# Graph network kernel: edge bias accumulated in PSUM by TensorE, first row selectors and last group's values placed elsewhere

**Profiler page.** How to read it: one execution, slowest core, us unless ns; L and a number is a source line. 1 busy time by engine, 2 the same in 40 slices (tenths; PEclk the granted TensorE clock), 3 DMA queues, 4 the chain that set the end, 5 groups by cost and what they waited for, 6 DMA issues and landing times.

```text
span 1477.2 us, 20075 instructions
## 1 busy us (share of the span) xinstructions
PE 1262.5 (85%) x4723; PEld 684.2 (46%) x4723; DVE 1032.4 (70%) x1733; ACT 736.0 (50%) x2492; POOL 670.1 (45%) x737
## 2 busy tenths in 40 slices
PE   2699666644477899999999999899999999998997
PEld 1445222211132466666666666644444444444443
DVE  7625799955689999999999999859321145115066
ACT  2204566544555699999999999922100100101010
POOL 2777777777130688878888888300000000000030
PEclk7799799987799999999999999999999999999999
DMA  9712000000030799999999999740101002000001
GB/s 323 229 66 104 7 13 13 7 8 8 8 132 1 263 339 322 356 337 336 335 350 350 334 349 343 264 154 29 57 0 57 0 0 72 0 0 0 0 15 43
DMA packets 92900, 207.77 MB, mean 141 GB/s; under 512 B 28042, under 2 KB 37386, under 8 KB 92554
## 3 DMA queue, kind: packets, MB, share of 16 engines
q0 software_dynamic: 49088, 151.41, 28.3%
q1 hardware_dynamic: 43722, 55.34, 12.3%
HBM read 191.24 MB, written 15.45 MB: 140 GB/s over the span
## 4 chain that ended last, share of the span: by engine, by line
PE 47%; DVE 18%; POOL 17%; issue 12%; ACT 2%; DMA 1%; SPq 1%; DVEq 1%; POOLq 0%; ACTq 0%
POOL records L435 17%; PE ps L1410 11%; PE ps L1340 7%; DVE score L913 6%; PE ps L1319 6%; PE ps L1385 4%; PE ps L1425 4%; PE ps L1423 4%; PE ps L1399 4%; DVE PR L908 3%; PE ps L1374 2%; PE ps L1437 2%; PE ps L1435 2%; DVE ACC L929 2%; DVE PV L936 1%
## 5 line engine op out<-in xcount | busy, mean ns | idle before, releaser
L435 POOL DMA_INDIRECT records<-PV,row_i x256 | 266.1, 1040 | 106.9 <-issue 106.6
L495 POOL TENSOR_TENSOR Xw<-Xw,VECw 128x512 f32<-128x512 f32 x8 | 11.4, 1457 | 480.8 <-PE ps L1425 480.8
L1319 PE MATMUL ps<-W,ohT 128*128 x852 | 198.8, 384 | 22.5 <-DVE PR L908 16.9
L456 POOL DMA_INDIRECT KV<-kv_table,dst_i x140 | 136.7, 977 | 77.2 <-PE ps L1302 37.8
L1410 PE MATMUL ps<-CT,Xw 128*128 128x512 f32 x384 | 168.2, 600 | 2.3 <-DVE Xw L792 2.3
L913 DVE TENSOR_REDUCE score<-PR 128x32 f32<-128x2048 f32 x71 | 161.5, 2275 | 0.0
L1319 PEld LDWEIGHTS ps<-W,ohT 128*128 128x128 bf16 x852 | 83.4, 98 | 109.3 <-issue 31.9
L509 ACT ACTIVATE std<-var_e 128x1 f32<-128x1 f32 (+2 forms) x35 | 7.1, 204 | 253.5 <-DVE var_e L770 253.5
L570 ACT ACTIVATE TR<-iota_c,recs 128x128 bf16<-128x128 int16 x284 | 90.7, 390 | 79.6 <-DMA recs<-records 61.9
L1269 PE MATMUL ps<-W,oh_b 128*128 128x512 bf16 x280 | 71.9, 403 | 64.0 <-DVE W L876 64.0
L1410 PEld LDWEIGHTS ps<-CT,Xw 128*128 128x128 f32 x384 | 74.0, 193 | 95.6 <-issue 92.3
(11 more groups left out here) (237 smaller groups left out, 2357.4 us busy)
## 6 DMA issues: line engine op xcount, KB each, us to landing
inv_degree<-codes SPq DMA_DIRECT2D x71, 128.0 KB, 6.3
W<-weights_t SPq DMA_DIRECT2D x6, 1024.0 KB, 6.6
kv_table<-PR SPq DMA_DIRECT2D x8, 516.0 KB, 2.9
Xw<-in_x SPq DMA_DIRECT2D x2, 2048.0 KB, 9.4
records<-PV,row_i POOLq DMA_INDIRECT x256
weights_t<-ACC SPq DMA_DIRECT2D x3, 1024.0 KB, 5.0
weights_t<-KV SPq DMA_DIRECT2D x3, 1024.0 KB, 5.7
KV<-kv_table,dst_i POOLq DMA_INDIRECT x140, 7.1
```

Source lines behind the costliest of these rows:

```text
L435: nc.gpsimd.indirect_dma_start(out=records[:, :], out_offset=bass.IndirectOffsetOnAxis(ap=row_i[:, t:t + 1], axis=0), in_=rec_src[:, t, :] ...
L456: nc.gpsimd.indirect_dma_start(out=kvr[g % NGATHER][:, j, :], out_offset=None, in_=kv_table[:, :], in_offset=bass.IndirectOffsetOnAxis(ap= ...
L1319: last = mm(ps[:, j, :], ohT[:, g % 2, j, :], Qs[:, s, at, :], start=s == 0, stop=s == 2)
```

**Starting point.**

- median of 3 runs: 1477.86 us (1475.6 to 1478.76)
- profiled execution, own time: 1479.08 us
- its span: 1477.2 us
- busy over the span: TensorE, VectorE, ScalarE, GpSimd: 85%, 70%, 50%, 45%
- attention loop, first to last score reduction: 492.1 to 953.0 us
- busy from 650 to 700 us: TensorE, VectorE, ScalarE, GpSimd: 48.20, 49.43, 49.47, 40.13 of 50 us
- DMA busy share and rate in that stretch: 0.94, 330 GB/s

**Reference program.**

```python
q = (z @ Wq + bq).reshape(L, H, D)      # L=1024, H=8, D=64
k = (z @ Wk + bk).reshape(L, H, D)
v = (z @ Wv + bv).reshape(L, H, D)
scores = einsum('ehd,ehd->eh', q[row], k[col]) * D**-0.5 + bias   # E=32768 edges
m = segment_max(scores, row)
p = exp(scores - m[row])
ssum = segment_sum(p, row)
out = segment_sum((p / ssum[row])[:, :, None] * v[col], row)
```

**Patch.** The bias tile is added to the expanded shift by a matmul with the fp32 identity, which begins the accumulation in PSUM; the shift is now stored with a minus sign, and VectorE's separate bias add is gone. VectorE scales seven heads of the first tile instead of six. In the last group VectorE scales tiles 0 and 1 whole and ScalarE tiles 2 and 3. The row selectors of groups 0 and 1 are made after block 4 of the maxima instead of after the last even head.

```diff
-DVE_HEADS = 6
+DVE_HEADS = 7
...
+        def dve_heads(g, j):
+
+            if g == NG - 1:
+                return H if j < 2 else 0
+            return DVE_HEADS if j == 0 else 0
+
+        def act_tiles(g, j):
+
+            return g * GT + (j + 1) - (2 if g == NG - 1 else 0)
...
                 for j in range(GT):
-                    for h in range(0 if j else DVE_HEADS, H):
+                    if dve_heads(g, j) == H:
+                        continue
+                    for h in range(dve_heads(g, j), H):
...
                 vec.tensor_reduce(score[:, g % 2, :], prod_h, AX.X, ALU.add).then_inc(summed, 1)
                 dve.wait_ge(summed, g + 1)
-                by_tile = score[:, g % 2, :].rearrange("p (j h) -> p j h", j=GT)
-                vec.tensor_tensor(by_tile, by_tile, recs[:, g * GT:(g + 1) * GT, 2:RW], ALU.add).then_inc(biased, 1)
-                dve.wait_ge(biased, g + 1)
                 dve.wait_ge(shift_got, g + 1)
-                vec.tensor_tensor(zsc[:, g % 2, :], score[:, g % 2, :], shift_ps, ALU.subtract).then_inc(z_made, 1)
+                vec.tensor_tensor(zsc[:, g % 2, :], score[:, g % 2, :], shift_ps, ALU.add).then_inc(z_made, 1)
...
-                w = DVE_HEADS * DV
-                vec.tensor_tensor(pv[g % 2][:, 0, 0:w].rearrange("p (h d) -> p h d", d=DV),
-                                  kvr[g % NGATHER][:, 0, C:C + w].rearrange("p (h d) -> p h d", d=DV),
-                                  prob[:, g % 2, 0, 0:DVE_HEADS].unsqueeze(2).to_broadcast([P, DVE_HEADS, DV]),
-                                  ALU.mult).then_inc(pv_made, 1)
+                tiles = [j for j in range(GT) if dve_heads(g, j)]
+                for j in tiles:
+                    n = dve_heads(g, j)
+                    last = vec.tensor_tensor(pv[g % 2][:, j, 0:n * DV].rearrange("p (h d) -> p h d", d=DV),
+                                             kvr[g % NGATHER][:, j, C:C + n * DV].rearrange("p (h d) -> p h d", d=DV),
+                                             prob[:, g % 2, j, 0:n].unsqueeze(2).to_broadcast([P, n, DV]), ALU.mult)
+                last.then_inc(pv_made, 1)
...
                 if b:
                     odd_heads(b - 1)
+                if b == NB // 2:
+                    row_selectors(0)
+                    row_selectors(1)
             dve.wait_ge(even_max, NB * H // 2)
-            row_selectors(0)
-            row_selectors(1)
             odd_heads(NB - 1)
...
-            vec.tensor_tensor(shift[:, :, :], cmax[:, :, :], bmax_all[:, :].unsqueeze(1).to_broadcast([P, NB, H]),
-                              ALU.add).then_inc(shift_ready, 1)
+            vec.scalar_tensor_tensor(shift[:, :, :], cmax[:, :, :], -1.0,
+                                     bmax_all[:, :].unsqueeze(1).to_broadcast([P, NB, H]),
+                                     ALU.mult, ALU.subtract).then_inc(shift_ready, 1)
...
                 if g:
                     pe.wait_ge(z_made, g)
+                mm(shift_ps.rearrange("p (j h) -> p j h", j=GT), ident[:, :], recs[:, g * GT:(g + 1) * GT, 2:RW],
+                   start=True, stop=False)
                 for j in range(GT):
                     last = mm(shift_ps[:, j * H:(j + 1) * H], ohT[:, g % 2, j, :], shift[:, at, :],
-                              start=True, stop=True)
+                              start=False, stop=j == GT - 1)
...
-                    pe.wait_ge(act_pv_made, g * GT + (j + 1))
+                    if dve_heads(g, j) < H:
+                        pe.wait_ge(act_pv_made, act_tiles(g, j))
```

More of the change, by code:

```diff
@@ L215, in gnn @@
         q_ps, shift_got, prod_done = sem("q_ps"), sem("shift_got"), sem("prod_done")
-        summed, biased, z_made, p_made = sem("summed"), sem("biased"), sem("z_made"), sem("p_made")
+        summed, z_made, p_made = sem("summed"), sem("z_made"), sem("p_made")
         pv_made, agg_done, flushed = sem("pv_made"), sem("agg_done"), sem("flushed")
```

**Effect.** Run time stayed within half a per cent, down by 0.31%.

| | before | after |
|---|---|---|
| median (20 runs each) | 1477.57 us (1473.29 to 1483.88) | 1473.52 us (1468.92 to 1476.71) |
| ratio, 95% interval | | 0.9969 (0.9958 to 0.9979) |
| profiled execution, own time / span | 1479.08 / 1477.2 us | 1476.11 / 1474.3 us |

What follows compares the result with a forecast made beforehand. VectorE was taken to pace the loop at 6.58 us a group, with GpSimd the next limit: 6.51 us, 0.07 less, times 70 gives 5 us, plus 1 us ahead of the loop, 6 us; predicted 1472.0 us, range 1466.5 to 1478.0.

Steps and rivals of the forecast that it cites:

- VectorE paces the loop and gains 0.15 us in a group: Attention loop: VectorE, busy 99%, loses about 0.23 us and gains a seventh head, nearer 0.07 us; net 0.15 us a group.
- GpSimd is the next limit, so that 6.51 us come of it: Attention loop: GpSimd's gathers and selectors make 6.4 to 6.6 us, so a group takes 6.51 us, 0.07 less.
- TensorE pays 0.16 us a group for the fp32 matmul: Attention loop: the added fp32 matmul costs about 0.16 us, inside TensorE's 0.3 us wait; TensorE alone about 6.41 us.
- the way to a slower kernel by this matmul: Attention loop: matmul costs TensorE 0.4 us, period 6.65 us, time about 1482 us; any slower result was given 0.08.
- About 1 us gained ahead of the loop by the early row selectors: Ahead of the loop: the first queries no longer wait for the row selectors; about 1 us gained.
- The split of the last group is not on the path that ends last: Behind the loop: the split shortens a stretch that is not last; TensorE waits for output projection weights released by the group before.
- The loss by a colder TensorE that was feared: Behind the loop: a longer idle TensorE may restart at half clock, taking back ScalarE's some 0.8 us earlier end.

**Why the prediction was right in its range, and which steps missed.**

The forecast was 1472.0 us (1466.5 to 1478.0) and faster; measured were 1473.52 us. The main cause of the gain is the removal of the bias add from VectorE, which had no idle time in the attention loop: a kernel with that part alone took 1472.72 us, 0.39% (0.25 to 0.52) less than the kernel before, as much as all parts together. The loop gave 5.3 us in the profiled executions, where 5 us were forecast. That the total came within 2 us of the forecast is in part luck: 1 us was forecast ahead of the loop and 2.4 us were lost there, and the loop's end, put at nothing, gave 0.8 us in these executions.

- **VectorE paces the loop and gains 0.15 us in a group: the gain held, the pace was shared.** With GpSimd's selectors left out of the changed kernel a group takes 6.385 us; the kernel before, in the middle of its loop, where `ohT` was not stretched (6.44 and 6.66 us in turn), took 6.55. That is 0.165 us, in line with 0.23 us for the add and its wait, less the seventh head (65 elements more: 0.62 instead of 0.56 us). But GpSimd had no slack in the kernel before either: from 665 to 925 us it paused no longer than 0.33 us. Only up to 658 us did it wait for ScalarE, 0.24 us in every second group.
- **GpSimd is the next limit, so that 6.51 us come of it: held.** Measured 6.52 us, about 5.3 us over 68 groups. Gathers, selectors and the short pauses behind them fill GpSimd's whole group in the changed kernel: four gathers of 0.96 us, pauses of 1.07 us and 2.5 selectors of 0.64 us make 6.51 us. The way differed from what the word limit suggests. VectorE never waited for gathered rows; some of its operations were lengthened where they met GpSimd's work, `ohT` from 0.351 to 0.435 us in the mean, and in the first third of the loop the fp32 product of the values from 0.62 to 0.78 us, until both engines took equally long for a group. When the selectors on GpSimd were moved ahead by one gather, with the same amount of work, the loop settled at 6.59 us; without them it ran at 6.385 us and the kernel took 1462.54 us. So GpSimd's share of the work holds back a further 11 us. How much of that is its occupancy and how much the lengthening at the meetings was not separated.
- The Trainium skill, page "SBUF — State Buffer", section "Who interferes with whom", states that VectorE's `tensor_scalar` can enter a mode that uses a pair of ports shared with GpSimd, while `tensor_reduce` on this chip cannot, and that the one that comes later is blocked for the whole of the other's instruction. The traces agree on who is hit: the reduction took 2.27 to 2.29 us in every kernel, also under GpSimd's selectors, and `ohT` between 0.33 and 0.60 us behind the loop's first groups. They do not agree on the order and the amount: an `ohT` that began 0.25 us into a selector, with the next one following, took 0.16 us more, and another that also began 0.24 us into a selector (738.54 us in the changed kernel) kept its 0.35 us, while that selector took 0.72 instead of 0.61 us.
- **TensorE pays 0.16 us a group for the fp32 matmul: held.** Where TensorE did not wait, from the first weight load of the fp32 sums to the first of the next queries 3.95 us passed (508.12 to 512.07 us), and 3.80 us before (499.23 to 503.03): 0.15 us. While it caught up from 505.96 to 531.32 us, TensorE took 6.34 us a group, where about 6.41 was forecast. It was no limit, and the way to a slower kernel by this matmul (6.65 us, 1482 us) was closed.
- **About 1 us gained ahead of the loop by the early row selectors: missed.** The first reduction came 0.6 us earlier, but the third 2.4 us later: TensorE had idled 2.15 us, its granted clock was 0.50, the lower level of 1.2 GHz, from 496 to 500 us, and twelve queries took 5.30 us instead of 2.76. The step took the early selectors for the cure of a slow start. The kernel with the selectors put back had a clock of 0.75 there; another with the selectors early, and six heads, had 1.00 and took 2.76 us after 2.13 us of idleness. Nor do the 0.6 us count: four kernels with early selectors had their first reduction at 486.3 to 492.0 us, three with late ones at 490.6 to 492.1. The clock varied with something that these runs don't isolate, and no effect of the selectors' place was shown.
- **The split of the last group is not on the path that ends last: held.** From the last reduction to the output projection a kernel with six heads and the old split took 18.0 us, one with six heads and the new split 18.4 us. TensorE still waits for the weights of the output projection, 0.28 us, 1.17 before. What shortened this end, 17.2 to 16.3 us, goes with the seventh head, which leaves ScalarE 25 activations instead of 26: four kernels with seven heads took 16.3 to 17.0 us there, three with six 17.2 to 18.4. That this comes of the weights' release by the group before is argued, not shown. With six heads and all else kept, each group took 0.03 us less, and the kernel 1471.93 us: the seventh head moves about 2 us from the end into the loop and brings nothing that can be measured. The loss by a colder TensorE that was feared did not show: those eight matmuls took 3.70 us before and after.

**What to carry to other kernels.**

Where several engines have no slack, an instruction taken from the pacing one also changes when its neighbours run: look in the new trace for untouched instructions whose mean time moved, here `ohT` from 0.351 to 0.435 us. Here VectorE and GpSimd fell into step without VectorE waiting at a semaphore: its group took 6.52 us, as long as GpSimd's, instead of 6.385, although it showed no idle time at all. Time each part of a combined change alone: here one part gave the whole gain, and moving one head from ScalarE to VectorE gave and took 2 us.

**What the runs showed of the hardware.**

- VectorE's 128x512 bf16 compare took 0.35 us alone, 0.51 us where one of GpSimd's fp32 selectors began while it ran, and 0.60 us where it began 0.5 us into the issue of a gather by GpSimd; it kept 0.35 us where it began together with a gather's issue. At one kind of meeting it was GpSimd's selector that took 0.72 instead of 0.61 us. The 128x2048 fp32 reduction took 2.27 to 2.29 us whatever GpSimd did.
- An fp32 matmul of 32 columns by a 128x128 identity, two instructions whose weight loads are listed at 190 ns each, lengthened TensorE's group by 0.15 us when it followed other fp32 matmuls.
- With the bias part alone, the eight first matmuls of the output projection took 5.42 us, at a granted clock of 0.50 from 960 to 964 us, against 3.70 us in the kernels before and after. The wait for weights ahead of them was 1.18 us, and 1.17 us in the kernel before, so its length does not decide this.
